# A graph-attention kernel on one core: zero-tile matmuls in place of identity turns while the weights load

## The chip, the cores and the metric

The kernel runs on one core of a Trainium2 chip. The metric is the device time of one execution in microseconds (us). The engines are named as the profile names them: PE is TensorE (PEld is its loading of weights into the array, which can lie beside a running matmul), DVE is VectorE, ACT is ScalarE, POOL is GpSimd, SP is SyncE, here a queue that only issues transfers.

## The reference

There are 32 graphs of 256 nodes with 256 features, `x` of shape (32, 256, 256), each with an adjacency matrix `adj` of 0 and 1 of shape (32, 256, 256). Two layers follow each other. What of it matters here is the start of the first:

```python
# layer 0
Q = x @ Wq; K = x @ Wk; V = x @ Wv
sc = einsum('bld,bmd->blm', Q, K) / sqrt(256)
sc = where(adj == 0, -inf, sc)
w = softmax(sc)
y = x + einsum('blm,bmd->bld', w, V) @ Wo + bo
h = layer_norm(y, gamma, beta)
# layer 1: the mean of the neighbours by each of two edge labels, then
out = relu(concat(means) @ W + b) + h
result = layer_norm(out, gamma, beta)
```

## The kernel before

**Weights first.** The scores are x (Wq Wk^T) x^T, so the kernel makes the product Wq Wk^T once, and likewise Wv Wo, and then has one product fewer for every graph. To make it, TensorE turns (transposes) the four 128x128 blocks of Wq and the four of Wk by a transposing matmul against an identity, `turn_weight`, L396. VectorE copies the turned Wq out of PSUM with its sign changed (L1114, two instructions, one for each half), ScalarE copies the turned Wk (L793, also two). `query_weights`, L413, then does four fp32 matmuls of 128x256; it waits for both copies of a half before each pair. ScalarE rounds the result to a high part (L797) and VectorE subtracts it for the low part (L911). The first query of x by this product is `first_query`, L469; it needs the high part of both halves and the turned x of graph 0, high part first. Then Wv is turned, and Wv Wo made (`weight_product`, L405).

**Precision.** Every large product is done as three fp32r matmuls, high by low, high by high, low by high (`product`, L381, lines L384, L385, L388). The product of the weights is in plain fp32, which the trace shows as two records for one matmul.

**Order.** The program is written by hand for each engine, with semaphores. Every engine runs through its own list in order: the first graphs (0 to 4) are laid out one by one, then a loop over pairs of graphs takes the middle, and the last graphs are laid out again. TensorE's list starts at L579: wait for the identity, `keep_busy(14)`, wait for Wq, turn it, wait for Wk, turn it, product, wait for Wv and Wo, turn Wv, first query. `keep_busy`, L391, turns the identity against itself into a PSUM bank (BO0) that nobody reads until the first query is written there; a second call, `keep_busy(4)`, L596, fills a wait at the first graph's turn of probabilities. The identity is made on POOL by a memset of zeros (L1256) and a select (L1258).

**Transfers.** SP's queue issues Wq first, then two of the four x blocks of graph 0, and waits until Wk is there (L296) before it issues anything more; ACT's queue issues Wk, the other two x blocks, Wv and Wo, and only then does ScalarE load its table and begin. VectorE has nothing to do until the first half of Wq is turned (L1113). After the two copies it turns x of graph 0 (`x_turned`, L1021), from which ScalarE makes the high part (L726) and VectorE the low part.

Of the kernel before, what the change touches and what calls it, by code (L numbers as in the profile page):

```python
# [13 lines left out]
P = 128  # L14
# [5 lines left out]
def gnn_kernel(nc: bass.Bass, x, adj, Wq, Wk, Wv, Wo, bo, gamma0, beta0, W1, b1, gamma1, beta1, out):  # L20
# [12 lines left out]
    with ExitStack() as ctx:  # L33
        def sb(name, shape, dt=F32):
            return ctx.enter_context(nc.sbuf_tensor(name, shape, dt))

        def sem(name):
            return ctx.enter_context(nc.semaphore(name))
# [2 lines left out]
            return sb(name + "_hi", shape, F32R), sb(name + "_lo", shape, F32R)  # L41

        ident = sb("ident", [P, P])
        minus_half, eps_c = (sb(n, [P, T]) for n in ("minus_half", "eps_c"))
        edge_c = sb("edge_c", [P, 1])
        wq_s, wk_s, wv_s, wo_s = (sb(n, [P, C, D]) for n in ("wq_s", "wk_s", "wv_s", "wo_s"))
# [48 lines left out]
        BQ, BV, BS, BZ0, BZ1, BN0, BN1, BO0 = bank  # L95
# [86 lines left out]

        p_out, p_folded = sem("p_out"), sem("p_folded")
        p_in = [sem("p_in0"), sem("p_in1")]
        zeros_set, ident_set, const_set = sem("zeros_set"), sem("ident_set"), sem("const_set")
        wT_made, wqT_out, wkT_out, wvT_out, w_made, w_hi_set, w_ready = (
            sem(n) for n in ("wT_made", "wqT_out", "wkT_out", "wvT_out", "w_made", "w_hi_set", "w_ready"))

# [191 lines left out]
        def _(pe):  # L380
            def product(dst, terms, lo_set, count):  # L381

                for n, ((a_hi, _), (b_hi, b_lo)) in enumerate(terms):
                    pe.matmul(dst, a_hi, b_lo, start=(n == 0), stop=False)  # L384
                    pe.matmul(dst, a_hi, b_hi, start=False, stop=False)  # L385
                wait(pe, lo_set, count)
                for n, ((_, a_lo), (b_hi, _)) in enumerate(terms):
                    mm = pe.matmul(dst, a_lo, b_hi, start=False, stop=(n == len(terms) - 1))  # L388
                return mm

            def keep_busy(count):  # L391

                for _ in range(count):
                    pe.transpose(BO0[:, 0:P], ident[:, :], ident[:, :])

            def turn_weight(w, ps, halves):  # L396

                for e in halves:
                    for n in range(C):
                        turned_w = ps[:, e * D:(e + 1) * D].rearrange("p (k j q) -> p j k q", k=C, q=Q)  # L400
                        mm = pe.transpose(turned_w[:, n * C:(n + 1) * C, :, :],
                                          w[:, n, e * P:(e + 1) * P], ident[:, :])
                mm.then_inc(wT_made, 1)
# [9 lines left out]
            def query_weights(parts):  # L413

                for e in range(C):
                    pe.wait_ge(wqT_out, e + 1)
                    pe.wait_ge(wkT_out, e + 1)
                    for k in range(C):
                        mm = pe.matmul(parts[k], wqT[:, e, k * P:(k + 1) * P], wkT[:, e, :],
                                       start=(e == 0), stop=(e == C - 1))  # L420
                        if e == C - 1:
                            mm.then_inc(w_made, 1)
# [128 lines left out]
            def neighbours(p, g):  # L551

                wait(pe, masks_set, J * (p + g + 1))
                for d in range(C):
                    nb_chunk(p, g, d)
# [16 lines left out]
            def step(p, c):  # L572
# [3 lines left out]
                query(p, c + 1)  # L576
                neighbours(p, c - 2)

            pe.wait_ge(ident_set, 1)  # L579
            keep_busy(14)  # L580
            for w_in, w, parts in ((wq_in, wq_s, wq_ps), (wk_in, wk_s, wk_ps)):
                pe.wait_ge(w_in, 16)
                for e in range(C):
                    turn_weight(w, parts[e], (e,))
            query_weights((BZ0[:, 0:D], BV[:, 0:D]))
            pe.wait_ge(vo_in, 32)
            turn_weight(wv_s, wv_ps, range(C))
# [6 lines left out]
            values(0, 0)  # L594
            turn_prob(0, 0)
            keep_busy(4)  # L596
            scores(0, 1)
            pe.wait_ge(v_lo_set, 1)
# [307 lines left out]
        def _(dve):  # L906
# [102 lines left out]
            def degrees(p, c):  # L1009

                wait(dve, mask_n_set, T * J * (p + c + 1))
                wait(dve, z_b_set, T * (p + c - 1))
                dve.reciprocal(inv_degree[:, c % 2, :], degree[:, c % 2, :]).then_inc(inv_degree_set, 1)
# [72 lines left out]
            def step(p, c):  # L1086
# [22 lines left out]
                mask(p, c, 1, 1)  # L1109
                degrees(p, c - 1)  # L1110

            for e in range(C):
                dve.wait_ge(wT_made, e + 1)  # L1113
                dve.tensor_scalar(wqT[:, e, :], wq_ps[e][:, e * D:(e + 1) * D], -1.0, None, ALU.mult)\  # L1114
                   .then_inc(wqT_out, 1)
# [289 lines left out]
```

## Time and profile before

| | us |
|---|---|
| median of 3 runs | 359.5 |
| lowest and highest | 359.4, 359.66 |
| the profiled execution, its own time | 360.12 |
| its span, first to last instruction | 358.30 |
| mean granted clock of TensorE | 0.996 |
| PE, DVE, ACT, POOL busy | 347.5, 333.8, 330.1, 307.1 |

The profiled execution is one of many; its time holds 1.82 us beside the span. "Busy" is the union of an engine's instructions in the trace. A matmul's record lasts longer than the time until the next one may start, as matmuls are pipelined: to see what one costs in a row of them, take the distance of their starts, or the length of the merged row less one record, divided by their count less one.

### The profile page before, as it was taken

What the parts mean: (1) busy time and instruction counts of PE and PEld (TensorE: products, weight loads), DVE (VectorE), ACT (ScalarE), POOL (GpSimd) and SP (SyncE); (2) the same over time, 40 slices, a digit from 0 to 9 for tenths busy, and PEclk for the clock granted to TensorE, in tenths of its full rate; (3) what the DMA queues carried; (4) which work ended last, traced back from release to release, by engine and by line L of the source; (5) the groups of instructions that cost most, each with busy time, mean ns of one, the idle gap of its engine ahead of it and who ended that gap; (6) DMA issues with size and microseconds to landing.
All of it is one profiled execution on the core that took longest, in us unless ns stands there. A gap on an engine that the chain in (4) does not pass through costs nothing.

```text
span 358.3 us, 10078 instructions
## 1 busy us (share of the span) xinstructions
PE 347.5 (97%) x2626; PEld 332.1 (93%) x2626; DVE 333.8 (93%) x1101; ACT 330.1 (92%) x840; POOL 307.1 (86%) x387
## 2 busy tenths in 40 slices
PE   8999999999999999999999999999999999999991
PEld 6998999999999999999999999999999999999881
DVE  2898789999999999999999999999999999999897
ACT  3678899999999999999999999999999999999963
POOL 0267588999999999999999999999999999999976
PEclk9999999999999999999999999999999999999998
DMA  7849556886767666666766767676666667663203
GB/s 206 235 118 164 103 161 165 162 192 175 191 176 188 160 176 178 179 178 178 187 166 176 179 175 186 164 189 169 179 173 175 178 178 181 179 172 90 61 0 118
DMA packets 134983, 58.75 MB, mean 164 GB/s; under 512 B 101168, under 2 KB 134960, under 8 KB 134960
## 3 DMA queue, kind: packets, MB, share of 16 engines
q1 hardware_dynamic: 133312, 57.31, 62.9%
q10 hardware_dynamic: 1648, 1.18, 1.1%
q8 instruction: 9, 0.15, 0.2%
q14 instruction: 14, 0.11, 0.2%
HBM read 34.60 MB, written 15.47 MB: 140 GB/s over the span
## 4 chain that ended last, share of the span: by engine, by line
PE 79%; POOL 7%; ACT 5%; DMA 3%; issue 2%; DVE 2%; SPq 0%; POOLq 0%; DVEq 0%; ACTq 0%
PE bank L388 17%; PE bank L385 17%; PE bank L384 17%; PE bank L441 14%; PE bank L461 4%; PE bank L465 4%; PE bank L460 4%; POOL y L1288 1%; POOL rstd L1274 1%; ACT y L665 1%; DMA wq_s<-in_L_gnn_Wq_dram 1%; POOL y L1324 1%; DMA prob_blocks<-prob_scratch 1%; ACT square L678 1%; ACT prob L709 1%
## 5 line engine op out<-in xcount | busy, mean ns | idle before, releaser
L665 ACT ACTIVATE y<-y,affine 128x256 f32<-128x256 f32 x122 | 66.3, 594 | 3.1 <-POOL affine L1280 3.1
L385 PE MATMUL bank<-w_hi,nb_hi 128*128 128x256 f32 x248 | 64.3, 282 | 0.0
L384 PE MATMUL bank<-w_lo,nb_hi 128*128 128x256 f32 x248 | 64.1, 281 | 0.0
L678 ACT ACTIVATE square<-y,ln_sum 128x256 f32<-128x256 f32 x122 | 61.4, 504 | 2.1 <-DVE y L966 0.6
L1317 POOL TENSOR_TENSOR x_bo<-x_s,bo_r 128x512 f32<-128x512 f32 x32 | 41.5, 1297 | 13.2 <-DMA bo_r<-in_L_gnn_bo_dram 10.1
L925 DVE TENSOR_SCALAR_CACHE_REDUCE mask_n<-adj_s 128x256 bf16<-128x256 int32 x128 | 51.2, 407 | 0.3
L388 PE MATMUL bank<-w_hi,nb_lo 128*128 128x256 f32 x248 | 49.9, 283 | 0.3 <-DVE nb_lo L911 0.2
L1274 POOL TENSOR_TENSOR rstd<-var_eps,minus_half 128x2 f32<-128x2 f32 x64 | 44.5, 696 | 5.0
L385 PEld LDWEIGHTS bank<-w_hi,nb_hi 128*128 128x128 f32 x248 | 46.7, 188 | 0.0
L384 PEld LDWEIGHTS bank<-w_lo,nb_hi 128*128 128x128 f32 x248 | 46.7, 188 | 0.0
L1304 POOL TENSOR_TENSOR h_lo<-h,h_hi 128x512 fp32r<-128x512 f32 x31 | 40.2, 1297 | 5.1 <-ACT h_hi L737 4.7
L1324 POOL TENSOR_TENSOR y<-y,gamma_r 128x512 f32<-128x512 f32 x30 | 38.9, 1296 | 6.0 <-ACT y L665 4.7
L1297 POOL TENSOR_TENSOR h<-y,beta_r 128x512 f32<-128x512 f32 x31 | 40.1, 1292 | 3.6 <-POOL y L1293 1.7
L1293 POOL TENSOR_TENSOR y<-y,gamma_r 128x512 f32<-128x512 f32 x31 | 40.3, 1298 | 2.6 <-ACT y L665 2.4
L911 DVE TENSOR_TENSOR nb_lo<-bank,nb_hi 128x512 fp32r<-128x512 f32 x62 | 41.8, 680 | 0.0
L688 ACT ACTIVATE maskT<-mask_t 128x512 fp32r<-128x512 bf16 x64 | 39.6, 622 | 0.1
L1288 POOL TENSOR_TENSOR y<-y,beta_r 128x512 f32<-128x512 f32 x30 | 38.9, 1298 | 0.1
L388 PEld LDWEIGHTS bank<-w_hi,nb_lo 128*128 128x128 f32 x248 | 38.2, 188 | 0.7 <-DVE nb_lo L911 0.7
L441 PE MATMUL bank<-maskT,h_hi 128*128 128x512 f32 x120 | 37.9, 397 | 0.0
L441 PE MATMUL bank<-maskT,h_lo 128*128 128x512 f32 x120 | 37.8, 396 | 0.0
L731 ACT ACTIVATE nb_hi<-bank 128x512 fp32r<-128x512 f32 x62 | 35.6, 583 | 0.4 <-PE bank L545 0.4
L709 ACT ACTIVATE prob<-neg_score,neg_max 128x256 f32<-128x256 f32 x64 | 32.0, 507 | 1.2 <-DVE neg_max L940 1.1
(160 smaller groups left out, 1236.8 us busy)
## 6 DMA issues: line engine op xcount, KB each, us to landing
adj_s<-in_adj_dram SPq DMA_DIRECT2D x32, 256.0 KB, 2.9
x_s<-in_x_dram SPq DMA_DIRECT2D x32, 256.0 KB, 2.8
x_blocks<-in_x_dram SPq DMA_DIRECT2D x126, 64.0 KB, 2.5
out_dram<-y SPq DMA_DIRECT2D x31, 256.0 KB, 2.2
prob_scratch<-prob SPq DMA_DIRECT2D x27, 256.0 KB, 2.2
prob_blocks<-prob_scratch SPq DMA_DIRECT2D x108, 64.0 KB, 2.3
mask_t<-mask_n SPq DMA_TRANSPOSE x64, 2.8
w_s<-in_L_gnn_W_dram SPq DMA_DIRECT2D x1, 512.0 KB, 4.6
```

What stands on the lines that cost most here:

```text
L384: pe.matmul(dst, a_hi, b_lo, start=(n == 0), stop=False)
L385: pe.matmul(dst, a_hi, b_hi, start=False, stop=False)
L388: mm = pe.matmul(dst, a_lo, b_hi, start=False, stop=(n == len(terms) - 1))
L441: mm = pe.matmul(nb_ps[d][:, :], part[:, m, d * P:(d + 1) * P], maskT[:, c % 2, m, :, :].rearrange("p j n -> p (j n)"), start=(n == 0 and ...
L665: act.activation(y, y, ACT.Identity, bias=affine[:, g % 2, layer, 0, t:t + 1], scale=affine[:, g % 2, layer, 1, t:t + 1]).then_inc(norm_se ...
L678: act.activation(square[:, T * layer + t, :], ends(layer, g)[t][:, 0:D] if g >= late(layer) else y[:, t, :], ACT.Square, scale=-float(D), ...
L911: return dve.tensor_tensor(lo, full, hi.bitcast(F32), ALU.subtract)
L925: dve.tensor_scalar(mask_n[:, c % 2, t, j, :], adj_s[:, c % 2, t, :], float(j + 1), DEGREE_EPS, ALU.is_equal, ALU.add, accum_out=degree[:, ...
L1274: pool.tensor_tensor(rstd[:, root(layer, g), :], var_eps[:, root(layer, g), :], minus_half[:, :], ALU.pow)\
L1288: pool.tensor_tensor(y, y, over_tiles(beta1_r), ALU.add).then_inc(out_set, 1)
L1317: pool.tensor_tensor(x_bo[:, g % 2, :, :], x_s[:, g % 2, :, :], over_tiles(bo_r), ALU.add)\
L1324: pool.tensor_tensor(y, y, over_tiles(gamma1_r), ALU.mult).then_inc(scaled1, 1)
```

## The change

A tile `blank` of 128x128 fp32 is filled with zeros by VectorE, as its first instruction. TensorE waits for it and does 17 matmuls of it by its own first 64 columns, into the bank that the identity turns used. After that it waits for the identity (which the turns of the weights need) and goes on as before; the 14 identity turns are gone. Three identity turns are put between the last turn of Wk and the product of the weights.

```diff
+        blank = sb("blank", [P, P])
...
-        zeros_set, ident_set, const_set = sem("zeros_set"), sem("ident_set"), sem("const_set")
+        blank_set, zeros_set, ident_set, const_set = (sem(n) for n in ("blank_set", "zeros_set", "ident_set", "const_set"))
...
+            def warm_up(count):
+
+                for _ in range(count):
+                    pe.matmul(BO0[:, 0:P // 2], blank[:, :], blank[:, 0:P // 2], start=True, stop=True)
+
             def keep_busy(count):
 
                 for _ in range(count):
...
+            pe.wait_ge(blank_set, 1)
+            warm_up(17)
             pe.wait_ge(ident_set, 1)
-            keep_busy(14)
             for w_in, w, parts in ((wq_in, wq_s, wq_ps), (wk_in, wk_s, wk_ps)):
                 pe.wait_ge(w_in, 16)
                 for e in range(C):
                     turn_weight(w, parts[e], (e,))
+            keep_busy(3)
             query_weights((BZ0[:, 0:D], BV[:, 0:D]))
...
+            dve.memset(blank[:, :], 0.0).then_inc(blank_set, 1)
             for e in range(C):
                 dve.wait_ge(wT_made, e + 1)
```

## Rows read from the trace of the kernel before

**Rows 1.** The page: busy time of each engine, and the span in 40 slices.

```profile
PE 347.5 (97%) x2626; PEld 332.1 (93%) x2626; DVE 333.8 (93%) x1101; ACT 330.1 (92%) x840; POOL 307.1 (86%) x387
...
PE   8999999999999999999999999999999999999991
```

**Rows 2.** Busy time by stretch; columns: stretch, its length, engines, granted clock, transfers.

```profile
1.50:4.80 3.30, 3.25 (x14) 2.85 (x14) 0.00 (x0) 1.28 (x1) 0.12 (x4) 1.00 0.72 209
...
12.00:25.00 13.00, 13.00 (x109) 12.90 (x108) 11.08 (x35) 9.53 (x24) 6.16 (x5) 1.00 0.66 175
25.00:30.00 5.00, 4.23 (x37) 4.03 (x36) 4.09 (x14) 4.29 (x11) 4.33 (x5) 1.00 0.45 120
30.00:330.00 300.00, 299.90 (x2302) 288.74 (x2301) 290.19 (x972) 292.46 (x744) 274.07 (x338) 1.00 0.68 172
```

**Rows 3.** The chain that ended last, 0 to 12 us; columns: start, length, what.

```profile
0.73 4.11 DMA wq_s<-in_L_gnn_Wq_dram
...
4.88 1.56 PE bank L401 x6
...
6.46 0.39 ACT wkT L793
...
6.99 2.16 PE bank L419 x8
...
9.62 0.50 PE bank L478 x2
```

**Rows 4.** The identity turns: shortest, median and longest in ns, first and last start.

```profile
L394 PEld LDWEIGHTS bank<-ident x14: 183/230/230, 1.5 to 4.1; 128*128 128x128 f32 x14
L394 PE MATMUL bank<-ident x14: 421/421/476, 1.5 to 4.4; 128*128 128x128 f32 x14
```

**Rows 5.** Turns and products of the weights: by line, then in order of time.

```profile
L401 PE MATMUL bank<-ident,wk_s x4: 421/422/422, 5.8 to 6.4; 128*128 128x128 f32 x4
L401 PEld LDWEIGHTS bank<-ident,wv_s x4: 139/141/143, 8.8 to 9.2; 128*128 128x128 f32 x4
L401 PE MATMUL bank<-ident,wv_s x4: 273/273/273, 9.0 to 9.3; 128*128 128x128 f32 x4
...
L419 PEld LDWEIGHTS bank<-wkT,wqT x8: 190/190/330, 7.0 to 8.6; 128*128 128x128 f32 x8
L419 PE MATMUL bank<-wkT,wqT x8: 379/379/653, 7.0 to 8.8; 128*128 128x256 f32 x8
...
5.79 1.06 PE L401 MATMUL bank<-ident,wk_s 128*128 128x128 f32 x4
...
6.96 0.28 PEld L419 LDWEIGHTS bank<-wkT,wqT 128*128 128x128 f32 x1 [0.51 <-DVE wqT L1114]
6.99 0.87 PE L419 MATMUL bank<-wkT,wqT 128*128 128x256 f32 x2
...
8.99 0.60 PE L401 MATMUL bank<-ident,wv_s 128*128 128x128 f32 x4
...
11.13 1.89 PE L409 MATMUL bank<-wo_s,wvT 128*128 128x256 f32 x8
```

**Rows 6.** The other engines in order of time, 0 to 9 us; start, length, engine.

```profile
0.73 0.20 POOL L1256 MEMSET ident<- 128x128 f32 x1 [0.29 <-POOLq L1394]
...
1.18 0.29 POOL L1258 TENSOR_SCALAR_AFFINE_SELECT ident<-ident 128x128 f32<-128x128 f32 x1 [0.25 <-POOL ident L1256]
...
5.34 0.39 SPq L284 DMA_DIRECT2D adj_s<-in_adj_dram  x1
...
5.61 0.85 DVE L1114 TENSOR_SCALAR wqT<-bank 128x256 f32<-128x256 f32 x2 [5.61 <-PE bank L401]
...
7.79 0.69 DVE L911 TENSOR_TENSOR xT_lo<-bank,xT_hi 128x512 fp32r<-128x512 f32 x1 [0.70 <-ACT xT_hi L726]
```

**Rows 7.** POOL in order of time, 11 to 30 us.

```profile
14.91 1.29 POOL L1317 TENSOR_TENSOR x_bo<-x_s,bo_r 128x512 f32<-128x512 f32 x1 [1.90 <-DMA x_s<-in_x_dram]
...
23.53 1.29 POOL L1317 TENSOR_TENSOR x_bo<-x_s,bo_r 128x512 f32<-128x512 f32 x1 [1.20 <-DVE y L978]
```

## The prediction

> **What bounds the kernel now.** I began with the busy shares and the 40 slices: TensorE is busy 97% of the 358.30 us span and at 8 or 9 tenths in every slice but the last [rows 1]. The reader should see that nothing else is near it, so that a delay of TensorE at the start is not made good later. The table by stretch says the same with more detail: 13.00 us busy of 13.00 from 12 to 25 us, 299.90 of 300.00 from 30 to 330, with one soft place, 4.23 of 5.00 between 25 and 30 us [rows 2]. Then I read the chain of work that ended last, in its first 12 us, since the change lies there [rows 3]: the load of Wq until 4.84, six turns of the weights until 6.44, ScalarE's copy of the first half of Wk until 6.85, the product of the two from 6.99 to 9.15, the turn of Wv, the first query. The first 14 identity turns are not on it: they start at 1.52, when POOL has made the identity, and their last record starts at 4.4 [rows 4], before Wq is there at 4.84. They are there for the clock.
>
> **The clock.** The table prints a granted clock of 1.00 from the first microsecond [rows 2], but the durations say otherwise: a turn of Wq or Wk takes 421 ns, the same instruction on Wv at 9.0 us takes 273 ns [rows 5]. By spacing, four turns of Wk take 1.06 us, less the last one's 0.42, over 3: 213 ns apart; four of Wv (0.60 - 0.27)/3: 109 ns. That is 1.2 and 2.4 GHz. The product places the step: its first record, at 6.99, takes 653 ns, every later one about 379 [rows 5]. The first two take 0.87 us from 6.99, of which the last 0.38 are the second's, so that starts at 7.48. The clock rose between 6.99 and 7.48 (I take 7.4), after TensorE had turned since 1.52 with one short stop before Wq. All of the turns of Wq and Wk and the first record of the product run at 1.2 GHz. This is what there is to gain.
>
> **The change, part by part.**
>
> *Removed:* 14 turns, 3.25 us, off the chain.
>
> *The zero tile.* A memset on VectorE, ahead of its first instruction, which waits until 5.61 anyway [rows 6]. That wait of 5.6 us hides it; without that cover it would cost its own length, 0.20 us by POOL's memset of a tile of the same size [rows 6]. SP's and ACT's queues and POOL's memset all begin at 0.73, so I put it at 0.73 to 0.93 [rows 3, 6], and TensorE's first matmul 0.05 later (the gap between the end of the identity, 1.18 + 0.29, and the first turn at 1.52), at 0.98. That is 0.54 us sooner than now. Nobody else waits for the tile.
>
> *The 17 matmuls.* The four fp32 matmuls of the product stand as eight records [rows 5], so 17 make 34 records. What one costs is the unknown. By what streams: a product's record of 256 columns is (1.89 - 0.38)/7 = 216 ns from the next at the high clock [rows 5], 64 columns are a quarter, 54 ns, and 107 ns at the low one. By its weight load, which still has 128 columns: a turn's first load takes 183 ns and the product's first one 0.28 us, 0.10 longer, both at the low clock; at the high one 141 and 190 ns [rows 4, 5]. If a turn's load takes half of a turn's spacing, the product's takes all of it, and the records stand 213 ns apart at the low clock and 109 at the high one. So the ends are 107 and 213 ns. The nearest rows are the turns themselves: their loads of 230 ns lie over each other and over the stream, and the spacing of 213 ns is that of the stream alone. I take 107 ns: 34 x 0.107 = 3.6 us, from 0.98 to 4.6, just ahead of Wq at 4.84. Both ends go into the cases. The Trainium skill, TensorE: Matmul & The Clock Gate, section LDWEIGHTS (loading the stationary operand), says that a load goes by its columns alone, 128 of them 107 ns, however few columns are streamed. It speaks against any gain from the half width once the clock is high; an estimate by it is the same 3.6 us.
>
> *What the clock does.* TensorE is at work from 0.98 instead of 1.52, without a stop until Wq. I take it that the clock is up when the turns of Wq start. The bounds: at best every turn and the product run at 2.4 GHz; at worst it rises at 7.4 as before. The rows show what each is worth. Six turns at the low clock took 1.56 us; at the high one 5 x 0.109 + 0.27 = 0.82 (0.27 is the last one's length) [rows 3, 5]. Wk must be there for the fifth, at 4.88 + 0.44 = 5.32; SP's queue, which waits for Wk, goes on at 5.34 [rows 6], so it just is. Sixth turn done near 5.72 instead of 6.44: the 0.74 shrinks by some 0.04 for the landing of Wk, **0.70 us**. The way from there to the product, 0.55 us, is ScalarE's copy and its gaps and stays. Then the product's second record comes 0.22 after the first instead of 0.49 (7.48 - 6.99): **0.27 us**. The sum is 0.97 us. The second halves are ready in time: the copies on ScalarE are 0.39 apart, on VectorE 0.43 [rows 3, 6], two pairs of the product's records also 0.43 and more.
>
> *Three turns ahead of the product.* They stand between the eighth turn and the product. At the high clock 3 x 0.109 = 0.33 us, from 5.9 to 6.2, under ScalarE's copy, which holds the product until 6.29: nothing. At the low clock 3 x 0.213 = 0.64 us from 6.64 (6.99 - 0.35, the end of the eighth turn's stream) to 7.28, which would hold the product by 0.3: they are free only if the clock has risen. What they write is a bank that no one reads before the first query.
>
> *What is late next.* x, turned on its own way through VectorE and ScalarE: its high part is there at 7.79, its low part at 7.79 + 0.69 = 8.48 [rows 6]. ScalarE is then free for the product's first half at 7.8, and the first query, which starts at 9.62 [rows 3], moves to 8.65, where it begins on the high part. Both are in time, with 0.2 us to spare, so the 0.97 goes through. After that POOL's second x_bo waits for a transfer of x until 14.91, with nothing of POOL's late behind it; the third, at 23.53, is released by VectorE itself [rows 7]. SP's transposing transfers wait for VectorE's masks, which come behind the product on VectorE, so this queue moves along with them. I let the whole gain pass; the stretch from 25 to 30 us, where TensorE is idle 0.77 us behind POOL and ScalarE, could give some of it back or more.
>
> *Sum.* The profiled execution took 360.12 us for a span of 358.30, 1.82 around it; less 0.97 that is 359.15. It stands 0.62 over the median of the runs, 359.5, so against the median I forecast **358.5 us**, with a range of its own of 358.1 to 359.0 (a few tenths kept or lost at the handovers).
>
> **The rivals.**
>
> *A. The weight load sets the pace of the 34 records (the other side).* Place: TensorE's queue ahead of the turns of Wq. For it: the product's load is longer than a turn's in rows 5. Against it: the spacing of the turns, which their loads do not set. If the warm-up ends at e, later than 4.88, the product's last record starts at e + 0.82 + 0.55 + 7 x 0.216 = e + 2.88, now 8.77 (8.99 - 0.22, from the turn of Wv behind it): it decides from e = 5.9, or 144 ns a record. With 213 ns throughout and the clock up at 7.4: 30 records by 7.4, four more at 0.109, e = 7.85, 1.95 us slower: **361.4 us**. If the clock were up at 4 us: 14 slow and 20 fast records, e = 6.2, 0.3 slower: 359.8. Chance 0.28, of which 0.18 is over 0.72 us.
>
> *B. The clock doesn't rise sooner, so the change doesn't do what it says.* The rise may belong to a beat of the chip's own, or to the real product, not to what comes first. For it: five microseconds of turns did not lift it, and it rose some 0.4 us after the product began. Then the turns stay as they are, and the three extra ones cost: product from 7.28, its second record some 0.28 later (0.12 at the low clock, the rest at the high one), at 7.56 instead of 7.48; 0.1 us slower, **359.6**. The Trainium skill, TensorE: Matmul & The Clock Gate, section Part 4: PE-mode transpose, says that turns don't count as work for the clock as matmuls do. The trace agrees in so far as the rise came only with the product; by that rule the 17 matmuls would lift it where the turns could not, which is my forecast, and the three turns would help nothing. Chance 0.20.
>
> *C. The gain is there and is taken back between 12 and 30 us* by a landing or by POOL's chain, whose idle of 0.77 us is of the gain's size: 359.3. Chance 0.07.
>
> **The numbers.** About 0.2%, 0.72 us, is what a measurement of this kernel can tell from no change. Forecast 0.45, of which 0.36 is beyond 0.72 us and 0.09 within. A 0.28: 0.18 slower, 0.10 within. B 0.20 and C 0.07, within, but for 0.01 of B. Faster 0.36, same 0.45 (0.09 + 0.10 + 0.19 + 0.07), slower 0.19. The range goes from 358.1, the forecast's lower end, through B, C and the light form of A to 360.7, which leaves out the heavy form of A, some 0.13, and a little below.
>
> **What would show it.** The first record of TensorE near 1.0; 34 records, their spacing near 107 or near 213 ns; the turns of Wq at 273 or at 421 ns; the eight turns over by 5.9; the product's first record at 6.3 and no longer than 0.38; the first query at 8.65. If the first turn of Wq starts after 5.9, A is true. If the turns still take 421 ns, B. If the first query is at 8.65 and the end has not moved, C. The forecast is wrong if the warm-up ends behind Wq, or if the clock's rise isn't tied to work before it.

## The result and the profile after

The changed kernel takes 363.88 us (median of 6 runs, 363.29 to 365.04) against 359.58 us for the kernel before beside it (6 runs, 359.4 to 360.59): ratio 1.0126, 95% interval 1.0112 to 1.0141, 4.3 us slower. The profiled execution took 363.98 us for a span of 362.1, against 360.12 and 358.30 before: 3.8 us of span.

TensorE in order of time, changed kernel, from the start of its first record to the first query (start, length, line, count); it answers to [rows 3, 5]:

```profile
1.05 7.52 PE L395 MATMUL bank<-blank 128*128 128x64 f32 x34 [1.05 <-DVE blank L1120]
8.36 1.06 PE L407 MATMUL bank<-ident,wq_s 128*128 128x128 f32 x4
9.21 1.06 PE L407 MATMUL bank<-ident,wk_s 128*128 128x128 f32 x4
10.07 0.75 PE L400 MATMUL bank<-ident 128*128 128x128 f32 x3
10.65 1.89 PE L425 MATMUL bank<-wkT,wqT 128*128 128x256 f32 x8
12.38 0.60 PE L407 MATMUL bank<-ident,wv_s 128*128 128x128 f32 x4
13.01 0.39 PE L484 MATMUL bank<-xT_hi,wqk_hi 128*128 128x256 f32 x1
```

Most of the story is in the first row: 34 records, the last one's 0.42 us taken off, over 33 gaps: (7.52 - 0.42)/33 = 215 ns apart. The first turn of Wq starts behind them, at 8.36, 3.5 us later than before, though Wq was there long before: its transfer, issued at 0.73, took 3.5 us to land, and SP's queue, which waits for Wk, went on at 4.71. The turn of Wv starts 3.39 us later than before, at 12.38 against 8.99, and so does the first query, 13.01 against 9.62. The same rows by line, shortest, median and longest in ns, answer to [rows 4, 5]:

```profile
L395 PEld LDWEIGHTS bank<-blank x34: 289/333/338, 1.0 to 8.0; 128*128 128x128 f32 x34
L395 PE MATMUL bank<-blank x34: 420/421/476, 1.1 to 8.1; 128*128 128x64 f32 x34
...
L407 PE MATMUL bank<-ident,wk_s x4: 421/421/421, 9.2 to 9.9; 128*128 128x128 f32 x4
```

The load now lasts 333 ns, 0.10 us more than a turn's 230. And all eight turns still take 421 ns: 7 us of zero matmuls did not lift the clock. It rose only during the last of the three turns, near 10.6 us: the three take 0.75 us, where three slow ones take 0.85, and the records of the whole product stand 216 ns apart, (1.89 - 0.38)/7.

From the first query to the end the delay grows by another 0.4 us of span. The waits of the changed kernel from 45 to 53 us (who waited for what: us in total, times, longest) show where:

```profile
DVE bank L1033 <- DMA x_blocks<-in_x_dram: 1.0, 1, 1.0
...
PEld bank L389 <- DVE nb_lo L919: 0.9, 1, 0.9
```

The same transfer held VectorE for 0.3 us in the kernel before; TensorE behind it waits 0.7 us more. This place moves by itself: a second profile of the kernel before (below) shows the same step, 1.2 us of VectorE's wait and 0.7 us of TensorE's. From the first query to the end the twelve profiles of this document take between 348.2 and 349.9 us, the two of the kernel before 348.7 and 349.5, the changed kernel 349.1. So I do not count the 0.4 us as the change's.

### The profile page after: what moved, and what is told of

It reads as the page before. It is cut to its first block, busy times and chain, and to the rows that moved or that the text cites. A ratio compares the mean times of both kernels' runs of the same rounds, so it can differ in the third digit from the quotient of the medians.

```text
span 362.1 us, 10126 instructions
## 1 busy us (share of the span) xinstructions
PE 351.6 (97%) x2649; PEld 336.9 (93%) x2649; DVE 334.0 (92%) x1102; ACT 330.0 (91%) x840; POOL 307.0 (85%) x387
## 4 chain that ended last, share of the span: by engine, by line
PE 75%; POOL 6%; ACT 2%; issue 1%; DVE 0%; POOLq 0%; DVEq 0%; ACTq 0%
PE bank L389 17%; PE bank L386 17%; PE bank L385 17%; PE bank L447 13%; PE bank L467 3%; PE bank L471 3%; PE bank L466 3%; POOL y L1297 1%; POOL rstd L1283 1%; POOL y L1333 1%; ACT y L673 1%; PE bank L551 1%; POOL y L1302 1%; POOL h L1306 1%; POOL h_lo L1313 0%
```

## Experiments

Each kernel is timed beside the kernel before on the same chip, so only ratios are compared between groups.

**Fewer matmuls.**

```diff
-            warm_up(17)
+            warm_up(8)
```

> The changed kernel with 8 warm-up matmuls instead of 17, three turns kept. If the whole loss is the length of the warm-up (34 records, 213 ns apart), 16 records end near 1.05 + 16 x 0.213 = 4.5 us, ahead of Wq, the first turn of Wq starts at 4.3 to 4.9 us as before, and the loss of 4.3 us falls to what the three turns cost, 0 to 0.4 us: 359.6 to 360.0. Rival: something else in the change (the matmuls on zeros hold the clock down, or a handover downstream) costs part of it for good: then over 360.5.

1.0029 (1.0012 to 1.0047), median 361.44 us against 360.35. TensorE, 0 to 11 us, then the product by line:

```profile
1.05 3.68 PE L395 MATMUL bank<-blank 128*128 128x64 f32 x16 [1.05 <-DVE blank L1120]
4.73 1.09 PE L407 MATMUL bank<-ident,wq_s 128*128 128x128 f32 x4
5.61 1.06 PE L407 MATMUL bank<-ident,wk_s 128*128 128x128 f32 x4
6.46 0.85 PE L400 MATMUL bank<-ident 128*128 128x128 f32 x3
7.10 3.07 PE L425 MATMUL bank<-wkT,wqT 128*128 128x256 f32 x8
```

```profile
L425 PE MATMUL bank<-wkT,wqT x8: 379/634/634, 7.1 to 9.8; 128*128 128x256 f32 x8
```

The warm-up now ends ahead of Wq, and 1.0126 - 1.0029 = 0.97%, 3.5 us, of the loss are gone, as much as the first turn of Wq had been late: that was the overrun of the queue. But 0.29% stays, 1.05 us (0.4 to 1.7 by the interval), more than the expectation of 0 to 0.4 and on the side of its rival. The product's median record takes 634 ns, not 379: most of the product ran at the low clock, which rose past 9 us. So this kernel has a loss that isn't the length of the warm-up.

**Half the weights to load.** 17 matmuls, whose result has 64 rows:

```diff
-                    pe.matmul(BO0[:, 0:P // 2], blank[:, :], blank[:, 0:P // 2], start=True, stop=True)
+                    pe.matmul(BO0[0:P // 2, 0:P // 2], blank[:, 0:P // 2], blank[:, 0:P // 2], start=True, stop=True)
```

> The changed kernel with all 17 matmuls, but each with only 64 columns of weights (an output of 64 rows). The stream of 64 columns is the same. If the weight load sets the pace, a record now takes half, some 107 ns, the 34 end near 4.7 us, and the time is 359.6 to 360.1. Rival: a fixed cost of 213 ns for a record at the low clock, whatever it loads: then they end at 8.3 us as before and the time stays at 363.9.

0.9990 (0.9970 to 1.0010). TensorE in order of time, and the warm-up by line:

```profile
1.05 3.89 PE L395 MATMUL bank<-blank 128*64 128x64 f32 x34 [1.05 <-DVE blank L1120]
4.87 1.12 PE L407 MATMUL bank<-ident,wq_s 128*128 128x128 f32 x4
5.78 1.06 PE L407 MATMUL bank<-ident,wk_s 128*128 128x128 f32 x4
6.63 0.70 PE L400 MATMUL bank<-ident 128*128 128x128 f32 x3
7.17 1.89 PE L425 MATMUL bank<-wkT,wqT 128*128 128x256 f32 x8
```

```profile
L395 PEld LDWEIGHTS bank<-blank x34: 182/227/231, 1.1 to 4.5; 128*64 128x64 f32 x34
```

34 records with the same stream, (3.89 - 0.31)/33 = 108 ns apart instead of 215, the load 227 ns instead of 333. The weight load set the pace; a fixed price of a record is ruled out. The clock rose within the three turns (0.70 us for three, 0.85 when all are slow), near 7. This is the warm-up as the forecast had priced it, over at Wq's landing, and yet the turns of Wq and Wk still ran slow in this profile, and the time is 0.1% under that of the kernel before, not the 0.27% of the forecast (which the interval just reaches).

**The three turns**, added alone to the kernel before, and taken alone from the changed one.

```diff
                     turn_weight(w, parts[e], (e,))
+            keep_busy(3)
             query_weights((BZ0[:, 0:D], BV[:, 0:D]))
```

> The kernel before with nothing but the three identity turns added ahead of the product. If they run at the low clock they end at 6.64 + 0.64 = 7.28 us, past the copy of Wk that releases the product at 6.99: 0.1 to 0.3 us slower, 359.7 to 359.9. If the clock is up by then, or comes up sooner by the work in the gap, no loss or a gain of up to 0.3.

1.0001 (0.9979 to 1.0023): no effect that can be seen. The interval is 0.8 us to either side, so the 0.1 to 0.3 us that the expectation named would not show in it.

> The changed kernel without the three turns, 17 matmuls kept. If the loss is the warm-up's alone, the time falls by no more than the 0.2 us by which the product waits for the third turn in the changed kernel's trace: 363.6 to 363.9. Rival: the turns at the low clock hold up more than that, or keep the clock: a change of over 0.5 us either way.

1.0127 (1.0104 to 1.0150), the same as with them, again to within 0.8 us: the three turns carry no part of the loss that can be measured. In the profile of this kernel the product starts sooner, at 10.41, but the clock rose only near 11.2, during its second record, and the first query starts at 13.24, later than with the turns:

```profile
10.41 2.35 PE L425 MATMUL bank<-wkT,wqT 128*128 128x256 f32 x8
```

The profile of the kernel before with the three turns added tells more than its time. Its 14 identity turns are those of the kernel before:

```profile
1.53 3.25 PE L394 MATMUL bank<-ident 128*128 128x128 f32 x14 [1.53 <-POOL ident L1259]
4.71 1.03 PE L401 MATMUL bank<-ident,wq_s 128*128 128x128 f32 x4
5.58 0.60 PE L401 MATMUL bank<-ident,wk_s 128*128 128x128 f32 x4
```

The turns of Wk take 0.60 us here, at the high clock, where they took 1.06 [rows 5], with the same work ahead of them. The moment at which the clock rises differs from one execution to the next.

**A stream without gaps.** 8 matmuls of full width, which have the same loads:

```diff
-                    pe.matmul(BO0[:, 0:P // 2], blank[:, :], blank[:, 0:P // 2], start=True, stop=True)
+                    pe.matmul(BO0[:, 0:P], blank[:, :], blank[:, :], start=True, stop=True)
...
-            warm_up(17)
+            warm_up(8)
```

> 8 zero matmuls of full width (128 columns streamed, 128 loaded) instead of 17 of half width. If the weight load alone sets the pace of the half-width ones, doubling the stream costs nothing: 16 records, still 213 ns apart at the low clock, from 1.05 to 4.5 us. For the clock: if it is the share of time in which columns stream that lifts it, this warm-up, which streams without a gap as the turns did, may lift it ahead of the turns of Wq (then they take 273 ns and the time is 358.5 to 359.0); if zeros or fp32 matmuls don't count, it rises late, as in the kernel with 8 half-width ones: 359.6 to 360.0.

0.9988 (0.9974 to 1.0002), against 1.0029 for 8 of half width. By line and in order of time:

```profile
L395 PEld LDWEIGHTS bank<-blank x16: 287/333/333, 1.0 to 4.2; 128*128 128x128 f32 x16
```

```profile
1.05 3.78 PE L395 MATMUL bank<-blank 128*128 128x128 f32 x16 [1.05 <-DVE blank L1120]
4.99 0.63 PE L407 MATMUL bank<-ident,wq_s 128*128 128x128 f32 x4 [0.16 <-DMA wq_s<-in_L_gnn_Wq_dram]
5.45 0.60 PE L407 MATMUL bank<-ident,wk_s 128*128 128x128 f32 x4
```

Twice the columns cost next to nothing (3.78 us against 3.68 for 16 records): the stream lay under the load. The clock was up at the first turn of Wq, which it was in no profile with half-width matmuls. The product begins at 6.40 here, and the first query at 8.84 instead of 9.62. Against the 359.58 us of the first section the ratio makes 359.15, close to the first case of the expectation, but the interval takes in 1.

A stream in bf16, 8 matmuls of 512 columns, one record each:

```diff
-        blank = sb("blank", [P, P])
+        blank = sb("blank", [P, 4 * P], BF16)
...
-                    pe.matmul(BO0[:, 0:P // 2], blank[:, :], blank[:, 0:P // 2], start=True, stop=True)
+                    pe.matmul(BO0[:, :], blank[:, 0:P], blank[:, :], start=True, stop=True)
...
-            warm_up(17)
+            warm_up(8)
```

> 8 zero matmuls in bf16 with 512 columns streamed and a 128-column load, one record each, so the stream sets the pace (some 427 ns apart at the low clock, 1.05 to 4.5 us) and the load lies under it. If a stream without gaps from 1.05 us on is what lifts the clock, it is up near the turns of Wq: 358.5 to 359.0. If it depends on something else (the moment in the execution, the real products), 359.5 to 360.0.

0.9990 (0.9977 to 1.0003).

```profile
5.82 0.73 PE L407 MATMUL bank<-ident,wk_s 128*128 128x128 f32 x4
```

The clock rose among the turns of Wk, near 6.1 us (four of them take 0.73 us), later than the 4.9 that the gain asked for. The ratio makes 359.2 us of 359.58, between the two cases of the expectation.

**Once more, for the clock alone**: the kernel before, 8 of half width and 8 of full width.

> The kernel before once more, unchanged, for the moment at which its clock rises. In its first profile that was near 7.4 us, in the profile with three added turns, with the same work until then, 5.5 us. If the moment differs from one execution to the next, it lies somewhere from 4.8 to 7.5 us here. If it is fixed by the work, it is 7.4 again.

> 8 half-width matmuls once more. If records that stream only half of their time don't count for the clock, it rises over 2 us after the turns of Wq began (4.8 us), as in the first profile of this kernel (9.4 us), so at 6.9 to 9.7 us. If the first profile was only an unlucky moment, it can be anywhere from 4.7 us on.

> 8 full-width matmuls once more. If a stream without gaps counts from its start at 1.05 us, the clock rises from 3.9 to 7.3 us. The rival, that the early rise at 4.7 us in the first profile was chance and zeros don't count: 7 us or later.

The kernel before, then 8 of half width, then 8 of full width:

```profile
5.68 0.96 PE L401 MATMUL bank<-ident,wk_s 128*128 128x128 f32 x4
6.88 1.97 PE L419 MATMUL bank<-wkT,wqT 128*128 128x256 f32 x8 [0.24 <-ACT wkT L793]
```

```profile
6.66 0.85 PE L400 MATMUL bank<-ident 128*128 128x128 f32 x3
7.30 2.10 PE L425 MATMUL bank<-wkT,wqT 128*128 128x256 f32 x8
```

```profile
5.72 0.74 PE L407 MATMUL bank<-ident,wk_s 128*128 128x128 f32 x4
6.30 0.49 PE L400 MATMUL bank<-ident 128*128 128x128 f32 x3
```

Slow or fast durations place the rise at about 6.4, 7.7 and 6.0 us. The kernel before rose near 7.4 in its first profile: it does differ by itself. With 7.7 the 8 of half width rose late once more, but this one profile doesn't exclude an unlucky moment; the 6.0 of the 8 of full width speaks against the rival that zeros don't count.

**9 of full width**, so that there is no gap before Wq (`warm_up(9)` in the kernel of 8 full ones).

> 9 full-width matmuls: 18 records end near 4.9 us, so that there is no gap before Wq. If the gap of 0.3 to 0.5 us delays the clock in some executions, this is faster than the kernel before by 0.1 to 0.3%; if the mean moment of the rise is set by the start alone, it stays within 0.1% of the kernel with 8 (0.12% faster than before, not clear of zero).

0.9986 (0.9971 to 1.0000). TensorE in order of time:

```profile
1.05 3.82 PE L395 MATMUL bank<-blank 128*128 128x128 f32 x18 [1.05 <-DVE blank L1120]
5.08 0.63 PE L407 MATMUL bank<-ident,wq_s 128*128 128x128 f32 x4 [0.21 <-DMA wq_s<-in_L_gnn_Wq_dram]
```

18 records in 3.82 us, where 16 took 3.78: the clock rose inside the warm-up, so the gap came back, shorter work being done sooner. The gain, 0.14%, can't be told from the 0.12% with 8, and both branches of the expectation allow it. The kernels with 8 and 9 of full width and the one in bf16 all come out 0.10 to 0.14% faster, each with an interval that reaches 1; a version that is clearly faster than the kernel before was not found.

## Why the prediction was wrong

**The step that failed** is the price of a record: "I take 107 ns". It took 213 to 215, the upper of the two ends. I had chosen the lower one by the spacing of the turns, but at the low clock a turn's load takes 230 ns, where the zero matmuls' loads take 333 ns for 128 columns and 227 for 64, and with those of 64 the records stood 108 ns apart. So a turn's load could lie under its stream of 213 ns; the half-width matmul kept the long load and halved the stream over it. The row that spoke for the upper end, the product's load in [rows 5], was read and outvoted. The estimate from the Trainium skill, TensorE: Matmul & The Clock Gate, section LDWEIGHTS (loading the stationary operand), 3.6 us for the 34 loads of 128 columns, is not what the low clock gave: 7.3 us. That the load goes by the columns of weights, the traces agree: 108 ns apart at 64 of them, 213 to 215 at 128, with 64 or with 128 columns streamed.

**The second step** is "the clock is up when the turns of Wq start". It rose near 10.6 us, later than the bound of 7.4 that I had called the worst. This step failed by itself too: in the profile of the narrow loads, where the price was right, the clock rose at 7.05. Rival A had the right mechanism and place, and even its heavy form, 361.4 us, was too small, because it let the clock rise at 7.4. With e = 8.36 the four spared slow records (0.5 us) and the fast turns it counted on (0.9, the three added ones with them) are gone: measured at the turn of Wv, 3.39 us instead of 1.95. The range, up to 360.7, had left this rival's heavy form out. Rival B's sign, turns at 421 ns, came as well, but B too let the clock rise at 7.4 and priced itself at 0.1 us.

By the trace and by the kernel with 8 matmuls, 3.5 us of the 4.3 are the overrun. What the clock did to the rest can be read from the first turn of Wq to the first query: 4.65 us in the changed kernel and 4.88 without the three turns, against 4.74, 4.55 and 4.25 in the kernel before (two profiles, and the one with three turns added). So against the kernel before the late clock costs the changed kernel little in these profiles; what it costs is the gain that was forecast. With 8 of half width this stretch takes 5.91 and 4.95, with full width 3.85, 4.41 and 3.86. The remaining 0.8 us of the 4.3 are not placed: the 0.4 us of span behind the first query are of the size by which the kernel moves from run to run.

**What held.** The zero tile was ready nearly when it was said to be: VectorE's memset begins at 0.83 and TensorE at 1.05, 0.07 us after the forecast. Four fp32 matmuls are eight records, so 17 are 34. The product's chain passes a shift of TensorE to the first query unchanged: 3.39 us at the turn of Wv and at the query; -0.78 us there with the full width. The 0.97 us that I gave an early clock was nearly the size of what the rows allow: 0.78 at the query with the clock up at the first turn. At the end that gain is smaller and not clear of zero (0.12% over 12 executions); not every one rises so early, as the second profile, at 6.0, shows.

**The three turns** held up the product by about 0.24 us in the changed kernel's profile (it starts at 10.65, and at 10.41 in the kernel without them), where I had worked out 0.3 for the low clock; in time neither adding nor removing them shows.

**The page's rule on turns**, Part 4: PE-mode transpose of the same page of the Trainium skill, under which turns do not count as work for the clock the way matmuls do and do not bring the high clock, is against what the runs show: with only turns behind it the clock rose by the turns of Wk (5.5 us in one profile, 6.4 in another), before any product. I had read the rise shortly after the product's start as support for it; that was one execution.

## What to carry to other kernels

Price a small matmul by the larger of its weight load and its stream, each from a row of the same kind of instruction; cutting the columns it streams saves nothing once the load is longer. A warm-up is work on an in-order queue: its length at the low clock must fit before the first operand lands, with the clock's rise not counted on. And a rise seen in one profile is one draw: look at several before a sum rests on it.

## What the runs showed of the hardware

**The half-width matmuls did not lift the clock.** Counted from TensorE's first record, the rise came after 5.9, 4.9 and 4.0 us with identity turns (two profiles of the kernel before, and the one with three turns added); after under 4, 4.9 and under 4 us with full-width zeros (8, 8 and 9), 4.9 with bf16 and 6.0 with the narrow loads, whose records of 64 columns stand 108 ns apart. With the half-width matmuls of 128 weight columns it came after 8.4, 6.7, 9.5 and about 10 us (8, 8, 17, and 17 without the three turns), which is 2 to 5 us after the turns of Wq began. 8 of half and 8 of full width have the same zeros, the same loads and the same 3.4 us; what differs is the stream, and the ratios, 1.0029 and 0.9988 with intervals apart (each against the kernel before on its own chip), say the same as the profiles. What exactly the chip counts was not tried. The moment has a spread of some 2 us for one kernel, and the two groups nearly touch (6.0 and 6.7), so that single profiles say little.

**The time of the kernel before varies as well**: over 29 executions on one chip it took 358.77 to 362.89 us. How much of that is the moment of the clock's rise, these runs don't show: the two profiles of 8 half-width matmuls rose 1.8 us apart, and the one that rose sooner took 361.52 us against 361.20. The three runs shown ahead of the prediction, within 0.3 us, made it look steadier than it is.
